# Patches' x from a pixel-major copy, centred by GpSimd, scaled after sampling

## The chip, the cores and the metric

The kernel runs on one core of one Trainium2 chip. The metric is the time of one execution on the device in microseconds (us). All data are float32.

## The reference

x is (8, 128, 64, 64). Two layers follow each other, each of the form x = x + f(gn(x)); gn takes mean and variance over groups of four channels. Layer 0 is a modulated deformable 3x3 convolution with dilation 2, layer 1 a spectral convolution (FFT, mix of the low modes, inverse FFT).

```python
def _L0_conv_ref(x, offset_w, offset_b, weight):
    om = _grouped_conv(x, offset_w, offset_b, DG)       # offsets and masks
    off = om[:, :DG * 2 * KK].reshape(B, DG, KK, 2, Ho, Wo)
    mask = jax.nn.sigmoid(om[:, DG * 2 * KK:]).reshape(B, DG, KK, Ho, Wo) * 2.0
    ...
    val = _bilinear_gather(xg, py, px) * mask[:, :, None]
    w = weight.reshape(Co, DG, Cg, KK)
    return jnp.einsum('bgckhw,ogck->bohw', val, w)

x = x + _L0_conv_ref(_gn(x), L0_conv_offset_w, L0_conv_offset_b, L0_conv_weight)
x = x + _L1_conv_ref(_gn(x), ...)
```

Sampling is linear in gn(x) = (x - mean) * rs, where mean and rs = (variance + 1e-5)^-0.5 belong to a channel; outside of the image the sampled value is zero.

## The kernel before

Layer 0 (build_l0) goes through the eight images; images 0 to 5 are a loop with one body, 6 and 7 are written out. While image b is sampled, image b+1 is prepared (prep), and the statistics of image b+2 are taken (ahead). An image has TILES = 9 steps; step t samples a band of eight rows, and convolves the band before.

Normalized x of an image is there twice. In SBUF, channels on partitions, with a margin (xpad; ScalarE's normalize, L289): the offset convolution reads it (maps_tap, L608). In DRAM, pixels first (xnt, the "xn_scratch" of the profile): from there patches of 8 rows by 4 columns are loaded, pixels on partitions (load_patch, L201), and TensorE samples by multiplying a patch with hat weights (sample, L594). The way into DRAM, for each of NCH = 8 chunks of 512 pixels:

- order_x (L270): GpSimd copies the chunk of xpad into xn in the order of columns modulo 4.
- turn_x (L635): TensorE transposes xn in four pieces into the PSUM bank x_ps.
- x_turned (L323): ScalarE copies x_ps into one of four stage buffers.
- store_turned (L211): SyncE stores the stage buffer into xnt.

In step t of image b, TensorE does: sample(b, t); turn_x(b+1, t); then turn_weights(b, t+1, k) for the nine taps (L647) by turns with conv(b, t-1, k) (L660, L663, L664). Step 0 (first_step) has the offset convolution of image b+1's upper half (maps_tap), turns 7, turn_x, turn 8, and sort_maps (L619); step 8 (last_step) the lower half, with the statistics' small matmuls (group_mean L671, group_variance L675), and no turn_x. conv's first tap waits for ScalarE's copies of all values sampled in this step (s_v0), and for VectorE's of the step before (s_v1).

ScalarE: upper_values (L299) copies the six groups of a step's sampled values (upper four rows of each band) out of two alternating PSUM banks into val; then x_turned; then weights_turned (L329). maps_bias (L306) adds the offsets' bias. VectorE: lower_values (L442) copies the lower rows; measure (L408, bn_stats of image b+2, steps 4 to 7); hats (L460 to L467) and weights (L475, outer products) for later steps; at the end the band with the residual (L525). In step 8 moments (L419 to L425), variance (L429), shift (L435) work out an image's mean and rs. SyncE issues all loads and stores in one list; each step begins when sampling is done: load_patch for step t+2, store_band (L191), store_turned, load_band (L186), and in step 3 load_x (L216) of image b+2. An order written out by hand sets all of this; nothing is planned by costs.

Image 0 has a start of its own, in which its eight turn_x lie between normalizations, maps and sortings, and group_mean(1) after them.

The lines around the turn of x in a common step:

```python
            def turn_x(n, c):
                pe.wait_ge(s_xn, PRIME + NCH * n + c + 1)
                pe.wait_ge(s_xe, PRIME + NCH * n + c)
                for a in range(4):
                    ins = pe.transpose(x_ps[:, 128 * a:128 * a + 128], xn[c % 2][:, 128 * a:128 * a + 128], ident[:])
                ins.then_inc(s_xt, 1)
```

## Time and profile before

| | |
|---|---|
| median of 3 runs | 2293.56 us (2291.0 to 2296.76) |
| the profiled execution | 2294.17 us, span 2292.4 us |
| TensorE busy | 2066.2 us (90%) |
| VectorE busy | 1335.7 us (58%) |
| ScalarE busy | 922.5 us (40%) |
| GpSimd busy | 120.2 us (5%) |
| layer 0 | from the start to about 1430 us |

The profile is of one execution. Busy time of TensorE is modelled at the ends of its pipelined matmuls, so that two neighbours overlap a little in the timeline (start, duration); distances are best taken from start to start. A number in brackets at the end of a timeline's line is the idle time of the engine ahead of it, and what ended it. L635 is line 635 of the kernel before.

### The profile page before, as it was taken

Reading aid. Unit: us, or ns where it says so; the run is one execution under the profiler, and the core shown is the slowest. Engines: PE = TensorE matmul, PEld = TensorE weight load, DVE = VectorE, ACT = ScalarE, POOL = GpSimd, SP = SyncE. Lnnn points to the kernel's source line nnn. Section 1 sums busy time; section 2 is a strip of 40 time slices with the busy share of each in tenths; the row PEclk is TensorE's granted clock in tenths of the full one; section 3 lists DMA queues with packets and bytes.
Section 4 is the critical chain, followed back from the end, with each engine's and each line's share of the span. In section 5 each row is a group of like instructions: output and inputs, shape, how many; then the busy total and the mean of one; then the engine's idle time right before and its main releaser. Section 6 shows DMA issues by size and latency. Waiting matters only on the chain. (4 is left out here: it accounts for less than half of the span.)

```text
span 2292.4 us, 67603 instructions
## 1 busy us (share of the span) xinstructions
PE 2066.2 (90%) x28293; PEld 1614.4 (70%) x28293; DVE 1335.7 (58%) x2000; ACT 922.5 (40%) x1765; POOL 120.2 (5%) x98
## 2 busy tenths in 40 slices
PE   5799999999999999999999999897787777877788
PEld 2577677677677677677677676886676666666688
DVE  4686586586586586587586672574434344333434
ACT  2454454454454454454554443541222222222243
POOL 3100100100100010010110000000000000000000
PEclk9899999999999999999999999899989999999999
DMA  5153253253253253253243331639999999999988
GB/s 176 48 148 93 67 147 93 66 148 93 69 145 93 65 148 94 64 147 97 70 108 93 75 95 55 258 136 418 414 401 408 413 416 414 418 402 413 414 338 330
DMA packets 112645, 463.68 MB, mean 202 GB/s; under 512 B 12784, under 2 KB 46832, under 8 KB 63728
## 3 DMA queue, kind: packets, MB, share of 16 engines
q1 hardware_dynamic: 110064, 442.66, 55.1%
q0 software_dynamic: 2304, 16.78, 1.8%
q8 instruction: 241, 3.95, 0.7%
q14 instruction: 36, 0.29, 0.0%
HBM read 408.79 MB, written 50.59 MB: 200 GB/s over the span
## 5 line engine op out<-in xcount | busy, mean ns | idle before, releaser
L329 ACT ACTIVATE samp<-turn_ps 128x512 f32<-128x512 f32 x624 | 350.5, 597 | 252.0 <-PE turn_ps L647 251.7
L475 DVE TENSOR_TENSOR outer<-rowh,near 128x768 f32<-128x768 f32 (+1 forms) x448 | 354.5, 851 | 158.0 <-PE turn_ps L647 157.9
L647 PEld LDWEIGHTS turn_ps<-table_ident,outer 128*128 128x128 f32 x2496 | 289.4, 142 | 154.3 <-issue 93.2
L1273 PE MATMUL l_ps<-pool,xin 128*16 128x128 f32 x8192 | 273.4, 278 | 137.3 <-DMA pool<-wspec 111.8
L594 PE MATMUL v_ps<-samp,patch 64*64 64x144 f32 x9248 | 346.7, 286 | 26.7 <-DVE val L442 11.3
L299 ACT ACTIVATE val<-v_ps 128x432 f32<-128x432 f32 (+2 forms) x432 | 212.7, 499 | 375.2 <-PE v_ps L594 370.9
L594 PEld LDWEIGHTS v_ps<-samp,patch 64*64 64x64 f32 x9248 | 289.1, 133 | 89.2 <-issue 85.7
L647 PE MATMUL turn_ps<-table_ident,outer 128*128 128x128 f32 x2496 | 347.2, 276 | 0.9 <-ACT samp L329 0.7
L1273 PEld LDWEIGHTS l_ps<-pool,xin 128*16 128x16 f32 x8192 | 209.1, 98 | 187.4 <-DMA pool<-wspec 121.3
L442 DVE COPY val<-v_ps 128x432 f32<-128x432 f32 (+1 forms) x384 | 218.9, 581 | 104.4 <-PE v_ps L594 88.6
L663 PE MATMUL conv_ps<-val,wcv 128*128 128x384 f32 (+1 forms) x768 | 270.4, 433 | 0.0
L1190 DVE COPY xin<-l_ps 128x512 f32<-128x512 f32 x128 | 88.6, 692 | 301.8 <-PE l_ps L1273 170.0
L660 PE MATMUL conv_ps<-val,wcv 128*128 128x512 f32 x384 | 196.3, 596 | 0.5 <-issue 0.5
L664 PEld LDWEIGHTS conv_ps<-val,wcv 128*128 128x128 f32 x768 | 145.1, 189 | 62.2
L664 PE MATMUL conv_ps<-val,wcv 128*128 128x128 f32 (+1 forms) x768 | 187.8, 326 | 0.0
L1148 ACT ACTIVATE xin<-l_ps 128x256 f32<-128x256 f32 x128 | 49.2, 384 | 287.0 <-PE l_ps L1309 283.9
L608 PE MATMUL v_ps<-xpad,wof 64*32 64x512 f32 x2304 | 144.4, 610 | 4.1 <-ACT xpad L289 1.5
L270 POOL COPY xn<-xpad 128x512 f32<-128x512 f32 x64 | 95.0, 1492 | 762.2 <-PE x_ps L635 539.2
L663 PEld LDWEIGHTS conv_ps<-val,wcv 128*128 128x128 f32 x768 | 125.8, 190 | 7.6 <-issue 0.5
L525 DVE TENSOR_TENSOR band<-conv_ps,band 128x512 f32<-128x512 f32 x64 | 44.3, 692 | 125.1 <-PE conv_ps L664 125.1
L1157 ACT ACTIVATE slots<-l_ps 128x512 f32<-128x512 f32 x64 | 62.7, 1066 | 134.0 <-PE l_ps L1326 134.0
L462 DVE SCALAR_TENSOR_TENSOR near<-near 128x1152 f32<-128x1152 f32 x64 | 105.0, 1641 | 2.2
(102 smaller groups left out, 2057.4 us busy)
## 6 DMA issues: line engine op xcount, KB each, us to landing
pool<-wspec SPq DMA_DIRECT2D x256, 1024.0 KB, 8.7
patch<-xn_scratch SPq DMA_DIRECT2D x272, 256.0 KB, 4.6
band<-x SPq DMA_DIRECT2D x64, 256.0 KB, 2.7
xn_scratch<-stage SPq DMA_DIRECT2D x64, 256.0 KB, 4.7
x_scratch<-band SPq DMA_DIRECT2D x64, 256.0 KB, 4.9
xin<-x_scratch SPq DMA_DIRECT2D x15, 1024.0 KB, 7.6
xraw<-x SPq DMA_DIRECT2D x7, 2048.0 KB, 8.5
pool<-x_scratch SPq DMA_DIRECT2D x12, 1024.0 KB, 8.7
```

Of the source, the lines that this page charges most:

```text
L299: act.activation(val[t % 2][:, k0:, 0:4, 12 * g:12 * g + n], v_ps[0][g % 2][:, 0:432].rearrange("p (k r c) -> p k r c", r=4, c=12)[:, k0:, ...
L329: act.activation(samp[:, :, 4 * k:4 * k + 4, 2 * (k % 3):2 * (k % 3) + W], turn_ps[bank(i, k)][:].rearrange("p (g r c) -> p g r c", g=DG, ...
L442: dve.tensor_copy(val[t % 2][:, :, 4:8, 12 * g:12 * g + n], v_ps[1][g % 2][:, 0:432].rearrange("p (k r c) -> p k r c", r=4, c=12)[:, :, :, ...
L462: dve.scalar_tensor_tensor(d[:], d[:], -1.0, d[:], ALU.mult, ALU.max).then_inc(s_abs, 1)
L475: return dve.tensor_tensor(dst, rows[:, :, :, None].to_broadcast([128, n, WIN, WIN]), cols[:, :, None, :].to_broadcast([128, n, WIN, WIN]) ...
L594: ins = pe.matmul(out[:, k0:, 4 * slot:4 * slot + 4], patch[t % 2][64 * h:64 * h + 64, j, CG * d:CG * (d + 1)], samp[64 * h:64 * h + 64, d ...
L608: ins = pe.matmul(off_ps[g][OMP * j:OMP * (j + 1), :], wof[CG * g:CG * (g + 1), k, :], xpad[CG * g:CG * (g + 1), at:at + 8, dx:dx + W], st ...
L647: ins = pe.transpose(turn_ps[bank(i, k)][:, 256 * g + 128 * j:256 * g + 128 * j + 128], src, ident[:])
L660: ins = pe.matmul(out, wcv[:, k, :], val[i][:, k, :, cols], start=(k == 0), stop=False)
L663: pe.matmul(out[:, 0:8 - n, :], wcv[:, k, :], val[i][:, k, n:8, cols], start=False, stop=False)
L664: ins = pe.matmul(out[:, 8 - n:8, :], wcv[:, k, :], val[1 - i][:, k, 0:n, cols], start=False, stop=(k == 8))
L1273: ins = pe.matmul(m_ps[n % 2][32 * j:32 * j + 2 * B, q * C:(q + 1) * C], xs[n % 2][:, k, (1 - r) * B:(3 - r) * B], wt[:, k % (NB // 2), r, :],
```

## The change

A copy of x laid out by pixels (xq) is made outside of the kernel and is one more input, with 256 KB for each chunk. SyncE loads a chunk of it into xn (load_pixels). GpSimd subtracts the channel means, spread over all partitions (mu), and writes the stage buffer (centre). order_x, turn_x and x_turned are gone. The scale rs is kept per channel and goes into the copies of sampled values (upper_values on ScalarE, lower_values on VectorE). Means get onto all partitions by a diagonal matrix on VectorE (diag) and a matmul with ones (spread_mean) in step 8. New waits: variance(n) waits for spread_mean and for all subtractions of the image before (mu is one buffer); keep_scale (step 8, first on VectorE) waits for the last upper copy of the image; centre waits for the loaded pixels and for the store of the chunk four before.

```diff
@@ -58,6 +58,12 @@
 
+def layout_pixels(x):
+
+    b = x.shape[0]
+    return np.ascontiguousarray(x.reshape(b, C, NCH, 4, 2, W // 4, 4).transpose(0, 2, 4, 6, 5, 3, 1)).reshape(b, NCH, 128, 4 * C)
+
+
 def layout_offsets(woff, boff):
...
@@ -108,6 +114,8 @@
 
+        ones, diag, mu, rs = sb("ones", [128, 128]), sb("diag", [128, 128]), sb("mu", [128, C]), sb("rs", [128, 1])
+
         turn_ps = [ps(f"turn_ps{i}") for i in range(2)]
...
@@ -122,13 +130,14 @@
         s_turn, s_ev = sem("bank_turned"), sem("bank_copied")
-        s_xn, s_xt, s_xe, s_xs = sem("x_ordered"), sem("x_turned"), sem("turned_x_copied"), [sem(f"turned_x_stored{i}") for i in range(4)]
+        s_xn, s_xe, s_xs = [sem(f"pixels_loaded{i}") for i in range(2)], sem("pixels_centred"), [sem(f"pixels_stored{i}") for i in range(4)]
+        s_dg, s_pm, s_mu, s_rs = sem("means_on_diagonal"), sem("means_spread"), sem("means_ready"), sem("scale_kept")
         s_patch = [sem(f"patch_loaded{i}") for i in range(2)]
         s_smp, s_v0, s_v1 = sem("values_sampled"), sem("upper_values_ready"), sem("lower_values_ready")
         s_conv, s_band = sem("conv_done"), sem("band_ready")
         s_bx, s_st = [sem(f"band_loaded{i}") for i in range(2)], [sem(f"band_stored{i}") for i in range(2)]
         s_fl, s_flp = sem("flag_step"), sem("flag_turned")
-        s_pass_sp, s_pass_pool, s_pass_pe = sem("passed_sync"), sem("passed_pool"), sem("passed_tensor")
+        s_pass_sp, s_pass_pool, s_pass_pe, s_pass_act = sem("passed_sync"), sem("passed_pool"), sem("passed_tensor"), sem("passed_scalar")
 
...
@@ -210,6 +219,11 @@
 
+            def load_pixels(n, c):
+                sp.wait_ge(s_xe, PRIME + NCH * n + c - 1)
+                sp.sem_inc(s_pass_sp, 1)
+                sp.dma_start(xn[c % 2][:], xq[bass.ds(n, 1), c].rearrange("a p f -> p (a f)")).then_inc(s_xn[c % 2], 16)
+
             def load_x(n):
...
@@ -226,6 +240,10 @@
                     store_turned(b + 1, t)
+                if prep and t < NCH - 1:
+                    load_pixels(b + 1, t + 1)
+                if ahead and t == NCH:
+                    load_pixels(b + 2, 0)
                 if 2 <= t < NCH:
...
@@ -237,12 +255,15 @@
 
+            load_pixels(0, 0)
+            load_pixels(0, 1)
             load_x(1)
             load_band(0, 0, 0)
             load_band(0, 1, 0)
             sp.wait_ge(s_edge, 16 * NEDGE)
             for c in range(NCH):
                 store_turned(0, c)
+                load_pixels(*divmod(c + 2, NCH)) if c + 2 <= NCH else None
                 if c < 2:
...
@@ -263,23 +285,24 @@
 
-            def order_x(n, c):
-                pool.wait_ge(s_norm, PRIME + NCH * n + c + 1)
-                pool.wait_ge(s_xt, PRIME + NCH * n + c - 1)
+            def centre(n, c):
+                if c == 0:
+                    pool.wait_ge(s_mu, n + 1)
+                pool.wait_ge(s_xs[c % 4], PRIME + 16 * (2 * n + c // 4))
+                pool.wait_ge(s_xn[c % 2], PRIME + 16 * (4 * n + c // 2 + 1))
                 pool.sem_inc(s_pass_pool, 1)
-                pool.tensor_copy(xn[c % 2][:].rearrange("p (e r k) -> p e r k", r=4, k=W // 4),
-                                 xpad[:, 2 + 8 * c:10 + 8 * c, 2:2 + W].rearrange("p e (k r) -> p e r k", r=4)).then_inc(s_xn, 1)
+                pool.tensor_tensor(stage[c % 4][:], xn[c % 2][:].rearrange("p (a c) -> p a c", c=C), mu[:, None, :].to_broadcast([128, 4, C]), ALU.subtract).then_inc(s_xe, 1)
 
             def step(b, t, prep, ahead):
                 if t < NCH and prep:
-                    order_x(b + 1, t)
+                    centre(b + 1, t)
                 if t == NCH and ahead:
                     root(b + 2)
 
             pool.wait_ge(s_pow, 1)
             root(0)
             for c in range(NCH):
-                order_x(0, c)
+                centre(0, c)
             root(1)
...
@@ -293,11 +316,14 @@
                 act.wait_ge(s_conv, PRIME + NCH * b + max(t - 1, 0))
+                if t == 0:
+                    act.wait_ge(s_rs, PRIME + b + 1)
+                    act.sem_inc(s_pass_act, 1)
                 for g in range(GROUPS):
                     n = min(12, PC - 12 * g)
                     act.wait_ge(s_smp, PRIME + 54 * b + 6 * t + g + 1)
                     act.activation(val[t % 2][:, k0:, 0:4, 12 * g:12 * g + n],
-                                   v_ps[0][g % 2][:, 0:432].rearrange("p (k r c) -> p k r c", r=4, c=12)[:, k0:, :, 0:n], ACT.Identity).then_inc(s_v0, 1)
+                                   v_ps[0][g % 2][:, 0:432].rearrange("p (k r c) -> p k r c", r=4, c=12)[:, k0:, :, 0:n], ACT.Identity, scale=rs[:, 0:1]).then_inc(s_v0, 1)
 
...
@@ -317,11 +343,6 @@
 
-            def x_turned(n, c):
-                act.wait_ge(s_xt, PRIME + NCH * n + c + 1)
-                act.wait_ge(s_xs[c % 4], PRIME + 16 * (2 * n + c // 4))
-                act.activation(stage[c % 4][:], x_ps[:].rearrange("p (a c) -> p a c", c=C), ACT.Identity).then_inc(s_xe, 1)
-
             def weights_turned(n, i, taps):
...
@@ -376,25 +393,19 @@
             act.wait_ge(s_const, 16 * NCONST)
-            act.wait_ge(s_zero, 3)
+            act.wait_ge(s_zero, 4)
             act.wait_ge(s_v, 6)
             for c in range(3):
                 normalize(0, c)
-            x_turned(0, 0)
             normalize(0, 3)
-            x_turned(0, 1)
             for c in range(4, NCH):
                 normalize(0, c)
             maps_bias(0, 0)
             for i in range(2):
                 maps_sorted(0, 0, i)
-            x_turned(0, 2)
-            x_turned(0, 3)
             maps_bias(0, 1)
             for i in range(2):
                 maps_sorted(0, 1, i)
-            for c in range(4, NCH):
-                x_turned(0, c)
             act.wait_ge(s_edge, 16 * NEDGE)
...
@@ -418,6 +429,7 @@
                 dve.wait_ge(s_v, v + 3)
+                dve.tensor_scalar(diag[:], ident[:], gs[:, 0:1], None, ALU.mult).then_inc(s_dg, 1)
                 dve.tensor_tensor(gs[:, 1:2], mv[:, 0:1], gs[:, 0:1], ALU.subtract).then_inc(s_fx, 1)
...
@@ -426,21 +438,32 @@
                 dve.wait_ge(s_pg, 2 * n + 2)
+                dve.wait_ge(s_pm, n + 1)
                 dve.tensor_scalar(gs[:, 3:4], x_ps[:, 1:2], 1e-5, None, ALU.add).then_inc(s_v, 1)
                 dve.tensor_scalar(gs[:, 7:8], gs[:, 0:1], -1.0, None, ALU.mult).then_inc(s_fx, 1)
+                dve.wait_ge(s_xe, PRIME + NCH * n)
+                dve.tensor_copy(mu[:], x_ps[:, 128:256]).then_inc(s_mu, 1)
 
             def shift(n):
                 dve.wait_ge(s_rt, n + 1)
                 dve.wait_ge(s_fx, 3 * n + 3)
                 dve.tensor_tensor(gs[:, 6:7], gs[:, 7:8], gs[:, 5:6], ALU.mult).then_inc(s_v, 1)
+
+            def keep_scale(n):
+
+                dve.wait_ge(s_v, 6 * n + 6)
+                if not (isinstance(n, int) and n == 0):
+                    dve.wait_ge(s_v0, PRIME + 54 * n)
+                dve.tensor_copy(rs[:], gs[:, 5:6]).then_inc(s_rs, 1)
+                dve.wait_ge(s_rs, PRIME + n + 1)
 
             def lower_values(b, t):
                 dve.wait_ge(s_conv, PRIME + NCH * b + max(t - 1, 0))
                 for g in range(GROUPS):
                     n = min(12, PC - 12 * g)
                     dve.wait_ge(s_smp, PRIME + 54 * b + 6 * t + g + 1)
-                    dve.tensor_copy(val[t % 2][:, :, 4:8, 12 * g:12 * g + n],
-                                    v_ps[1][g % 2][:, 0:432].rearrange("p (k r c) -> p k r c", r=4, c=12)[:, :, :, 0:n]).then_inc(s_v1, 1)
+                    dve.tensor_scalar(val[t % 2][:, :, 4:8, 12 * g:12 * g + n],
+                                    v_ps[1][g % 2][:, 0:432].rearrange("p (k r c) -> p k r c", r=4, c=12)[:, :, :, 0:n], rs[:, 0:1], None, ALU.mult).then_inc(s_v1, 1)
 
...
@@ -496,6 +519,8 @@
                     lower_values(b, t)
+                if prep and t == NCH:
+                    keep_scale(b + 1)
                 if ahead and t == NCH:
...
@@ -628,13 +654,6 @@
 
-            def turn_x(n, c):
-                pe.wait_ge(s_xn, PRIME + NCH * n + c + 1)
-                pe.wait_ge(s_xe, PRIME + NCH * n + c)
-                for a in range(4):
-                    ins = pe.transpose(x_ps[:, 128 * a:128 * a + 128], xn[c % 2][:, 128 * a:128 * a + 128], ident[:])
-                ins.then_inc(s_xt, 1)
-
             def turn_weights(n, i, k):
...
@@ -667,12 +686,15 @@
                 pe.wait_ge(s_v, 6 * n + 2)
-                pe.wait_ge(s_xe, PRIME + NCH * n)
                 pe.matmul(x_ps[:, 0:1], group[:], mv[:, 0:1], start=True, stop=True).then_inc(s_pg, 1)
 
             def group_variance(n):
                 pe.wait_ge(s_v, 6 * n + 4)
                 pe.matmul(x_ps[:, 1:2], group[:], gs[:, 2:3], start=True, stop=True).then_inc(s_pg, 1)
+
+            def spread_mean(n):
+                pe.wait_ge(s_dg, n + 1)
+                pe.matmul(x_ps[:, 128:256], ones[:], diag[:], start=True, stop=True).then_inc(s_pm, 1)
 
...
@@ -702,6 +723,7 @@
                         group_variance(b + 2)
+                        spread_mean(b + 2)
                 turn_weights(b + 1, 0, 3)
...
@@ -723,8 +745,6 @@
                 else:
-                    if prep:
-                        turn_x(b + 1, t)
                     turns = list(taps_turned(t + 1)) if t < NCH else []
...
@@ -740,23 +760,18 @@
             pe.wait_ge(s_const, 16 * NCONST)
-            pe.wait_ge(s_zero, 3)
+            pe.wait_ge(s_zero, 4)
             group_mean(0)
             group_variance(0)
-            turn_x(0, 0)
-            turn_x(0, 1)
+            spread_mean(0)
             maps(0, 0)
-            turn_x(0, 2)
             sort_maps(0, 0)
-            turn_x(0, 3)
             pe.wait_ge(s_om, PRIME + 2)
             maps(0, 1)
-            turn_x(0, 4)
             sort_maps(0, 1)
-            for c in range(5, NCH):
-                turn_x(0, c)
             group_mean(1)
             group_variance(1)
+            spread_mean(1)
             for k in range(TAPS):
```

## Rows read from the trace of the kernel before

**Rows 1.** The page: TensorE's busy tenths in 40 slices of the span.

```profile
PE   5799999999999999999999999897787777877788
```

**Rows 2.** Busy us (count) of PE, PEld, DVE, ACT, POOL, clock; step 6, image 5.

```profile
1053.90:1071.20 17.30, 17.11 (x207) 13.40 (x206) 10.86 (x15) 8.46 (x16) 0.00 (x0) 1.00 0.29 77
```

**Rows 3.** Timeline of TensorE, step 2 (start us, us, instruction, count [idle before]).

```profile
989.72 0.65 PE L635 MATMUL x_ps<-table_ident,xn 128*128 128x128 f32 x4
...
990.21 0.60 PE L647 MATMUL turn_ps<-table_ident,outer 128*128 128x128 f32 x4
...
990.65 1.02 PE L660 MATMUL conv_ps<-val,wcv 128*128 128x512 f32 x2
```

**Rows 4.** The same in the last image, which has no turn of x.

```profile
1303.41 0.66 PE L647 MATMUL turn_ps<-table_ident,outer 128*128 128x128 f32 x4
...
1304.04 1.10 PE L660 MATMUL conv_ps<-val,wcv 128*128 128x512 f32 x2
...
1320.44 0.65 PE L647 MATMUL turn_ps<-table_ident,outer 128*128 128x128 f32 x4
```

**Rows 5.** Timeline of ScalarE there.

```profile
1303.04 0.90 ACT L299 ACTIVATE val<-v_ps 128x432 f32<-128x432 f32 x2 [0.47 <-PE v_ps L594]
```

**Rows 6.** Groups of ScalarE by line and form (busy us, mean ns | idle before).

```profile
L323 ACT ACTIVATE stage<-x_ps 128x512 f32<-128x512 f32 x64 | 38.4, 600 | 13.9 <-PE x_ps L635 13.9
...
L306 ACT ACTIVATE om<-v_ps,bof 128x512 f32<-128x512 f32 x32 | 20.3, 683 | 49.2 <-PE v_ps L608 49.2
```

**Rows 7.** Timeline of step 0, TensorE, then ScalarE.

```profile
964.15 3.19 PE L619 MATMUL v_ps<-select,om 128*128 128x216 f32 x16
...
962.83 1.27 ACT L306 ACTIVATE om<-v_ps,bof 128x512 f32<-128x512 f32 x2 [2.30 <-PE v_ps L608]
```

**Rows 8.** Timeline of TensorE, step 8 of image 6.

```profile
1258.68 2.35 PE L594 MATMUL v_ps<-samp,patch 64*64 64x96 f32 x44 [0.17 <-ACT val L299]
```

**Rows 9.** Timeline of VectorE, step 8 of image 5.

```profile
1107.67 1.90 DVE L475 TENSOR_TENSOR outer<-rowh,near 128x384 f32<-128x384 f32 x3 [6.96 <-PE turn_ps L647]
```

**Rows 10.** Timeline: VectorE without and beside GpSimd; last, GpSimd without VectorE beside it.

```profile
1028.32 1.36 DVE L462 SCALAR_TENSOR_TENSOR near<-near 128x1152 f32<-128x1152 f32 x1
...
974.30 2.18 DVE L462 SCALAR_TENSOR_TENSOR near<-near 128x1152 f32<-128x1152 f32 x1
...
1025.13 1.17 POOL L270 COPY xn<-xpad 128x512 f32<-128x512 f32 x1 [15.24 <-PE x_ps L635]
```

**Rows 11.** The page: DMA issues (count, KB each, median us to landing).

```profile
band<-x SPq DMA_DIRECT2D x64, 256.0 KB, 2.7
...
xn_scratch<-stage SPq DMA_DIRECT2D x64, 256.0 KB, 4.7
...
xraw<-x SPq DMA_DIRECT2D x7, 2048.0 KB, 8.5
```

**Rows 12.** Timeline of VectorE, step 4 of image 4, then steps 1 and 4 of 5.

```profile
864.31 0.69 DVE L525 TENSOR_TENSOR band<-conv_ps,band 128x512 f32<-128x512 f32 x1 [1.00 <-PE conv_ps L664]
...
865.23 0.61 DVE L442 COPY val<-v_ps 128x432 f32<-128x432 f32 x1 [0.23 <-PE v_ps L594]
...
984.96 0.69 DVE L525 TENSOR_TENSOR band<-conv_ps,band 128x512 f32<-128x512 f32 x1 [0.94 <-PE conv_ps L664]
...
1025.74 1.29 DVE L408 BATCH_NORM_STATS2 stats<-xraw 128x6 f32<-128x512 f32 x2 [0.81 <-DMA xraw<-x]
```

**Rows 13.** Timeline of the start: SyncE, TensorE, VectorE.

```profile
28.24 0.33 SPq L216 DMA_DIRECT2D xraw<-x  x1
...
38.90 2.42 SPq L201 DMA_DIRECT2D patch<-xn_scratch  x4
...
63.63 0.56 PE L671 MATMUL x_ps<-mv,table_group 128*128 128x1 f32 x2 [0.78 <-ACT stage L323]
...
83.47 5.24 PE L594 MATMUL v_ps<-samp,patch 64*64 64x144 f32 x88 [7.43 <-DVE val L442]
...
65.64 0.16 DVE L429 TENSOR_SCALAR gs<-x_ps 128x1 f32<-128x1 f32 x1 [0.68 <-PE x_ps L675]
```

More of the change, by code:

```diff
@@ L78, in select_offsets, with build_l0 @@
     return sel.reshape(128, DG, QUARTER * OMC)
-def build_l0(nc, x, wofp, bofp, wconv, c_hat, c_select, c_group, c_ident, c_fw, c_fh, c_ih, c_iw, tables, xnt, x1, fint, B):
+def build_l0(nc, x, xq, wofp, bofp, wconv, c_hat, c_select, c_group, c_ident, c_fw, c_fh, c_ih, c_iw, tables, xnt, x1, fint, B):
     with ExitStack() as ctx:
@@ L165, in _ @@
         def _(sp):
-            for s in (s_norm, s_off, s_om, s_ot, s_cp, s_sig, s_turn, s_ev, s_xn, s_xt, s_xe, s_smp, s_v0, s_v1, s_conv, s_band, s_near, s_abs, s_min, s_hat,
-                      *s_out, *s_xs, *s_patch, *s_st):
+            for s in (s_norm, s_off, s_om, s_ot, s_cp, s_sig, s_turn, s_ev, s_xe, s_rs, s_smp, s_v0, s_v1, s_conv, s_band, s_near, s_abs, s_min, s_hat,
+                      *s_out, *s_xn, *s_xs, *s_patch, *s_st):
                 sp.sem_inc(s, PRIME)
@@ L256, in _ @@
             pool.memset(power[:], -0.5).then_inc(s_pow, 1)
+            pool.memset(ones[:], 1.0).then_inc(s_zero, 1)
             pool.memset(xpad[:], 0.0).then_inc(s_zero, 1)
@@ L335, in first_rows @@
                 act.wait_ge(s_off, PRIME + 2 * n)
-                act.wait_ge(s_xt, PRIME + NCH * n)
                 for c in range(5):
@@ L343, in first_step @@
                 weights_turned(b, 1, (7,))
-                x_turned(b + 1, 0)
                 weights_turned(b, 1, (8,))
@@ L365, in step @@
                 else:
-                    if prep:
-                        x_turned(b + 1, t)
                     if t < NCH:
@@ L540, in _ @@
             dve.wait_ge(s_const, 16 * NCONST)
-            dve.wait_ge(s_zero, 3)
+            dve.wait_ge(s_zero, 4)
             moments(0)
@@ L544, in _ @@
             shift(0)
+            keep_scale(0)
             hats(0, 0)
@@ L690, in first_step @@
                 turn_weights(b, 1, 7)
-                turn_x(b + 1, 0)
                 turn_weights(b, 1, 8)
@@ L725, in step @@
                 else:
-                    if prep:
-                        turn_x(b + 1, t)
                     turns = list(taps_turned(t + 1)) if t < NCH else []
@@ L1442, in _, with build @@
                 ins.then_inc(s_o, 1)
-def build(nc, B, x, woff, boff, wofp, bofp, wconv, wspec, c_hat, c_select, c_gsel, c_gpos, c_grow, c_group, c_ident,
+def build(nc, B, x, xq, woff, boff, wofp, bofp, wconv, wspec, c_hat, c_select, c_gsel, c_gpos, c_grow, c_group, c_ident,
           c_fw, c_fh, c_ih, c_iw, out):
@@ L1451, in build @@
         with nc.sbuf_tensor("fint", [1, 1], I32) as fint:
-            build_l0(nc, x, wofp, bofp, wconv, c_hat, c_select, c_group, c_ident, c_fw, c_fh, c_ih, c_iw, tables, xnt, x1, fint, B)
+            build_l0(nc, x, xq, wofp, bofp, wconv, c_hat, c_select, c_group, c_ident, c_fw, c_fh, c_ih, c_iw, tables, xnt, x1, fint, B)
             build_general(nc, fint, x, woff, boff, wconv, c_gsel, c_gpos, c_grow, c_group, c_ident, x1, B)
@@ L1472 @@
         "x": np.ascontiguousarray(np.asarray(x).reshape(B, C, PIX)),
+        "xq": layout_pixels(np.asarray(x)),
         "woff": woff, "wofp": wofp, "bofp": bofp,
```

## Prediction

> **What bounds the kernel now.** I read the page's slices first: TensorE is busy nine tenths and more up to about slice 24 of 40 [rows 1]; that is the first layer, which ends near 1430 us. The second layer behind it isn't touched. The page's chain of waits ends in the last store and is of no use here, so I went to the busy time by step and to the timelines. An image takes 172 us in nine steps; one of steps 1 to 7 takes 17.30 us, TensorE busy for 17.11 of them, VectorE for 10.9 there (up to 15 in others), ScalarE for 8.5, at the full granted clock [rows 2]. What shortens TensorE's list shortens the image, unless another engine's wait comes out in the gap. The reader is to see in the timelines which wait that is.
>
> **What is removed.** 64 times: four transposes of x (turn_x), their eviction by ScalarE, a reordering copy by GpSimd. From the start of one turn_x to that of the next instruction it is 0.49 us (989.72 to 990.21) [rows 3]. Eight turns lie in the start, 56 in the image loop (7 of them in a step 0). The naive gain is 56 x 0.49 = 27 us, 1.2%.
>
> **Why most of it doesn't come through.** turn_x stands between sampling and the first tap of the convolution, and that tap waits until ScalarE has copied out this step's last sampled values (upper_values, s_v0 in conv). The last image has no turn_x and shows what is left: turn of weights at 1303.41, first tap at 1304.04, so 0.63 us [rows 4] for a turn that takes 0.44 (990.21 to 990.65) when nothing is awaited [rows 3]. ScalarE's last two copies end at 1303.04 + 0.90 = 1303.94 [rows 5], and the tap starts 0.10 later. So a wait that turn_x hides now becomes the last one. The period without turn_x is 1320.44 - 1303.41 = 17.03 us [rows 4] against 17.30 [rows 2]: 0.27 gained per step, not 0.49.
> The change then makes just these copies longer: their scale is read from SBUF. No ScalarE copy with a scale alone is in the trace. The nearest rows are copies of 128x512 out of PSUM, 600 ns without an operand and 683 with a bias read from SBUF [rows 6]: +0.083. The last two copies would end 0.09 later if the second starts when its matmuls are done, 0.17 if it has to wait for the first; it starts about when the first leaves, so I take 0.12. Gain: 0.27 - 0.12 = 0.15 by the period; by the distance from sampling's end to the first tap, 0.93 now (989.72 to 990.65) [rows 3], it is 0.93 - 0.63 - 0.12 = 0.18. I take 0.17. Steps 1 to 7 of seven images: 49 x 0.17 = **+8.3 us** (49 x 0.10 = 5 at one end, 49 x 0.30 = 15 if the operand is free, at the other). In the last image the longer copies cost 7 x 0.1 = **-0.7**.
>
> **Step 0.** The sorting of the maps starts at 964.15, when ScalarE's two biased copies end (962.83 + 1.27 = 964.10) [rows 7]. turn_x lies in front of it under this wait, which doesn't move: **0** (at most 7 x 0.49 = 3).
>
> **Step 8.** There was no turn_x. Sampling is held by ScalarE's copy for 0.17 us once [rows 8]; with copies 0.09 longer and two buffers I count 0.1 at every second group, 2 per image, 8 images: **-1.6** (0 to -3). Two things are new. spread_mean on TensorE (128 columns) has no row; below, a quarter of turn_x's place, 0.12, above, all of it, 0.49 [rows 3]; f32 data need more passes than one transpose, so 0.3 x 6 = **-1.8**. keep_scale on VectorE waits for ScalarE's last copy. Queued behind it are moments, hats, variance and the next weights, and for these TensorE waits; but moments has to wait for sampling and group_mean anyway, and VectorE later stands 6.96 us waiting for TensorE [rows 9]. The 0.3 to 0.8 us of keep_scale, diag and mu are covered by that: 0, and 0.8 x 6 if it weren't there.
>
> **VectorE against GpSimd.** They hold each other up. Hats' second operation takes 1.36 us, 2.18 with a reordering copy beside it; the copy alone takes 1.17 [rows 10]. So a copy costs VectorE 0.8. Today it lies in hats in steps 1 to 3, and in step 4 beside the statistics, where it costs 0.1. In the new order SyncE issues load_pixels behind four patch loads, store_band and store_turned, some 5 us after sampling; it lands 2.7 us (as a band load) to 4.7 us (as a store) after that [rows 11]; so the subtraction starts 8 to 10 us after sampling, in the outer products. In steps 1 to 3 one block takes the other's place: 0. Step 4 has the least slack: VectorE idles 1.00 us before the band is added and 0.23 before the first lower copy [rows 12]. 1.23 - 0.17 (shorter step) - 0.8 + 0.1 leaves 0.36. But x of the image after next has been 0.81 too late there once [rows 12], and it is wanted earlier now with 256 KB more on the queue. I take **-1.5**, 0.25 x 6 (0 to -6).
> A GpSimd subtraction of two inputs at this size isn't in the trace. Below: the copy's 1.17. Above: both inputs read one after the other, 2.3. I take 1.2, as the copy reads a scattered pattern and the subtraction a plain one. The Trainium skill (GPSIMD Engine Reference, "Elementwise — side-by-side cycle accounting") has 4.5 us for a two-input add of 2048 elements, so 1.1 us for 512 as an estimate. Its page SBUF — State Buffer ("Who interferes with whom") says that a VectorE instruction with two SBUF inputs and a GpSimd one that reads SBUF shut each other out wholly; by it the block would be the whole 1.1, and step 4 would have 0.3 less slack.
>
> **Cheap edits.** The lower copies on VectorE become a multiplication by an operand in SBUF; bounded by ScalarE's +0.083 [rows 6], and below by 0. No tap of steps 1 to 7 waits for this step's lower copies, and sampling takes 0.9 us a group against 0.61 of a copy [rows 12]: 0. SyncE gets one more issue a step, in front of load_band, which waits about 4 us for store_band's landing anyway: 0, and load_x behind it isn't later. Without that cover it were 0.4 us, on no engine's path.
>
> **The start.** TensorE stands 7.43 us until 83.47 for VectorE, whose chain begins with variance(1) at 65.64; that hangs on group_mean(1) at 63.63, which stood behind eight turn_x [rows 13]. In the new kernel variance(1) waits instead for all eight subtractions of image 0 (s_xe), and these for pixel loads that SyncE issues by turns with stores and patch loads. load_x(1) was issued at 28.24 and the patch loads behind store 0's landing at 38.90, four of them in 2.42 us [rows 13]. Without turns between the normalizations I put load_x at 25.7 and these patch loads at 36.4 to 38.8; store 1 lands at 44; its patch loads end at 46.7; then pixel loads 4 and 5 land at 52, 6 and 7 at 57.5 to 59 (2.7 to 4.7 each [rows 11]); subtraction 7 ends at 59 to 61. Variance(1) at 60 in place of 65.6, diag and mu cost 0.5: **+5** (0 if the loads queue 5 us longer; +8 if each lands in 2.7).
>
> **Sum.** 8.3 - 0.7 + 0 - 1.6 - 1.8 - 1.5 + 5 = +7.7 us. The profiled execution took 2294.17 us (span 2292.4): 2286.5. It stands 0.6 above the median of the three runs, 2293.56; against that it is 2285.9. I say 2286.
>
> **Rivals.**
> A. The whole turn comes through, because the first tap doesn't really wait for ScalarE: 27 + 5 - 4 = 28 us, 2266. The 0.63 of the last image speaks against it. Chance 0.07.
> B. The subtraction holds VectorE so long that it becomes the bound in steps 1, 2 and 4, and the kernel gets slower. A subtraction of D blocks D - 0.4. Slack in step 1: 0.94 + 0.23 [rows 12] - 0.2 + 0.8 (the block in hats gone) = 1.8; step 2 alike, step 4 1.1. At D = 2.3: 0.1 + 0.1 + 0.8 per image, 6 us in six, gain nearly used up, 2291. At D = 3.3: 1.1 + 1.1 + 1.8 and 0.4 in step 3, 4.4 x 6 = 26 us less the 1.5 already counted, 2311. Slower by D = 2.6 or more. For it: two reads in place of one; against: the copy's 1.17 with the more scattered pattern. Chance 0.10 of no gain by it, 0.08 of slower.
> C. The pixel loads are awaited: the start brings nothing (2291), and x comes a microsecond later in step 4 (5 more, 2296). For it: the 0.81 above. Chance 0.18.
> D. That the change doesn't do what it says: 0.01; the lines take the means off before and multiply by the scale after sampling, which is linear.
>
> **How the numbers follow.** The forecast (2279 to 2291) has 0.56. A measurement of this kernel can tell about 0.3%, 6.9 us, from no change; the border, 2286.7, runs through the forecast. Faster: A and 0.40 of the forecast; same: its other 0.16, the first part of B and nearly all of C (0.15); slower: the second part of B and the worst of C. That makes 0.47, 0.41, 0.12. The range goes from 2275 (operand free +6, start +8) to 2299 (C, and B up to D = 2.6).
>
> **What the profile after would show.** ScalarE's copy of 128x432 at 0.62 us (0.53 now) and TensorE waiting for it ahead of the first tap, 0.75 us after the turn of weights; steps 1 to 7 at 17.1 us, step 4 the longest; step 0 as long as now; a subtraction of 1.2 us and longer outer products beside it; variance(1) near 60 us; the second layer unchanged. I am wrong above all if the subtraction takes over 2 us, if the scale costs ScalarE nothing, or if the start waits for pixels beyond 65 us.

## The result, and the profile after

The changed kernel takes 2308.45 us (median of 6 runs, 2304.47 to 2312.97), the kernel before beside it 2294.5 (6 runs, 2291.0 to 2300.38): ratio 1.0061, 95% interval 1.0042 to 1.008. It is slower, where 2286 was forecast, and outside the range. The profiled execution took 2307.26 us, with a span of 2305.5 against 2292.4.

Layer 0 ends at 1440.18 in place of 1429.46 (start of the same small matmul behind it). Distances from the start of one sampling to that of the next give where the 10.7 us come from:

| part | before | after | times | us | forecast, us |
|---|---|---|---|---|---|
| start, to step 1 of image 0 | 106.87 | 104.94 | 1 | -1.9 | -5 |
| step 0, images 1 to 6 | 23.59 | 23.65 | 6 | +0.4 | 0 |
| steps 1 to 7, images 0 to 6 (mean) | 17.148 | 17.195 | 49 | +2.3 | -8.3 + 1.5 |
| step 8, images 0 to 6 (mean) | 27.99 | 28.86 | 7 | +6.1 | +3.4 |
| last image | | | | +1.9 | +0.7 |
| from the last sampling on | 13.08 | 15.11 | 1 | +2.0 | 0 |

The +1.5 of the forecast is what VectorE was to lose to GpSimd. Layer 1, whose code is the same in all kernels, takes 862.9 and 865.3 us; over all profiled kernels it takes 861 to 875. The page after, first busy time, then groups (busy us, mean ns | idle before), then DMA issues:

```profile
PE 2054.6 (89%) x28053; PEld 1592.4 (69%) x28053; DVE 1354.8 (59%) x2024; ACT 925.3 (40%) x1701; POOL 125.0 (5%) x99
...
L294 POOL TENSOR_TENSOR stage<-xn,mu 128x512 f32<-128x512 f32 x64 | 99.7, 1559 | 927.7 <-issue 578.4
...
xn<-xq SPq DMA_DIRECT2D x64, 256.0 KB, 5.1
```

The work taken off TensorE is gone from the list (2054.6 us busy against 2066.2), and still the time grew: TensorE waits more, and in some stretches runs at a lower clock (last section). The copies of sampled values by form (out of PSUM into val), before and then after:

```profile
L442 DVE COPY val<-v_ps 128x432 f32<-128x432 f32 x320 | 194.3, 608 | 103.2 <-PE v_ps L594 88.6
L299 ACT ACTIVATE val<-v_ps 128x432 f32<-128x432 f32 x320 | 169.9, 531 | 323.1 <-PE v_ps L594 320.9
```

```profile
L465 DVE TENSOR_SCALAR val<-v_ps,rs 128x432 f32<-128x432 f32 x320 | 213.4, 668 | 104.8 <-PE v_ps L620 96.0
L325 ACT ACTIVATE val<-v_ps,rs 128x432 f32<-128x432 f32 x320 | 198.7, 621 | 312.8 <-PE v_ps L620 301.1
```

VectorE's takes 668 ns in place of 608, ScalarE's 621 in place of 531. TensorE's waits in sampling that ended with a VectorE copy, before and then after (us in total, times, longest):

```profile
PE v_ps L594 <- DVE val L442: 11.3, 10, 7.4
```

```profile
PE v_ps L620 <- DVE val L465: 31.6, 96, 11.3
```

The longest of each, 7.4 and 11.3 us, lies in the start; the others rose from 3.9 us in 9 waits to 20.3 in 95. A common step after, TensorE's timeline (image 5, step 3), which answers to [rows 3]:

```profile
1006.01 1.70 PE L620 MATMUL v_ps<-samp,patch 64*64 64x144 f32 x48
1007.90 1.70 PE L620 MATMUL v_ps<-samp,patch 64*64 64x144 f32 x48 [0.19 <-DVE val L465]
1009.78 1.46 PE L620 MATMUL v_ps<-samp,patch 64*64 64x144 f32 x40 [0.18 <-DVE val L465]
1011.17 0.66 PE L666 MATMUL turn_ps<-table_ident,outer 128*128 128x128 f32 x4
1011.87 1.13 PE L679 MATMUL conv_ps<-val,wcv 128*128 128x512 f32 x2
...
1013.71 1.03 PE L679 MATMUL conv_ps<-val,wcv 128*128 128x512 f32 x2
```

And ScalarE's beside it:

```profile
1010.81 1.01 ACT L325 ACTIVATE val<-v_ps,rs 128x432 f32<-128x432 f32 x2 [0.52 <-PE v_ps L620]
1011.86 0.60 ACT L350 ACTIVATE samp<-turn_ps 128x512 f32<-128x512 f32 x1
```

Before, the sampling ahead of [rows 3] ran through:

```profile
984.74 5.05 PE L594 MATMUL v_ps<-samp,patch 64*64 64x144 f32 x136
```

The step was 17.30 and is 17.35. turn_x is gone: -0.49. Sampling takes 5.16 (1006.01 to 1011.17) in place of 4.98 (984.74 to 989.72 before), with two waits for the copies that empty its two PSUM banks: +0.18 (the two waits are 0.37 in brackets, but from start to start only 0.18 is added). From the turn to the first tap it is 0.70 in place of 0.44: +0.26. From there to the second tap 1.84 in place of 1.73: +0.11. Together +0.06, by the steps +0.05.

### The profile page after: what moved, and what is told of

The parts are those of the page before. It is cut to its first block and busy times, and to the rows that moved or that the text cites. A ratio compares the mean times of both kernels' runs of the same rounds, so it can differ in the third digit from the quotient of the medians.

```text
span 2305.5 us, 67132 instructions
## 1 busy us (share of the span) xinstructions
PE 2054.6 (89%) x28053; PEld 1592.4 (69%) x28053; DVE 1354.8 (59%) x2024; ACT 925.3 (40%) x1701; POOL 125.0 (5%) x99
## 5 line engine op out<-in xcount | busy, mean ns | idle before, releaser
L498 DVE TENSOR_TENSOR outer<-rowh,near 128x768 f32<-128x768 f32 (+1 forms) x448 | 363.2, 870 | 135.7 <-PE turn_ps L666 135.7
L325 ACT ACTIVATE val<-v_ps,rs 128x432 f32<-128x432 f32 (+2 forms) x432 | 247.3, 588 | 362.7 <-PE v_ps L620 350.5
L465 DVE TENSOR_SCALAR val<-v_ps,rs 128x432 f32<-128x432 f32 (+1 forms) x384 | 241.4, 641 | 105.2 <-PE v_ps L620 96.4
L1205 DVE COPY xin<-l_ps 128x512 f32<-128x512 f32 x128 | 88.5, 692 | 301.1 <-PE l_ps L1288 177.7
L679 PE MATMUL conv_ps<-val,wcv 128*128 128x512 f32 x384 | 202.8, 614 | 3.6 <-issue 0.6
L294 POOL TENSOR_TENSOR stage<-xn,mu 128x512 f32<-128x512 f32 x64 | 99.7, 1559 | 927.7 <-issue 578.4
L1188 DVE COPY xin<-l_ps 128x512 f32<-128x512 f32 x64 | 61.3, 1030 | 69.6 <-PE l_ps L1312 69.6
```

Of the source, the lines that this page charges most:

```text
L294: pool.tensor_tensor(stage[c % 4][:], xn[c % 2][:].rearrange("p (a c) -> p a c", c=C), mu[:, None, :].to_broadcast([128, 4, C]), ALU.subtr ...
L325: act.activation(val[t % 2][:, k0:, 0:4, 12 * g:12 * g + n], v_ps[0][g % 2][:, 0:432].rearrange("p (k r c) -> p k r c", r=4, c=12)[:, k0:, ...
L465: dve.tensor_scalar(val[t % 2][:, :, 4:8, 12 * g:12 * g + n], v_ps[1][g % 2][:, 0:432].rearrange("p (k r c) -> p k r c", r=4, c=12)[:, :, ...
L498: return dve.tensor_tensor(dst, rows[:, :, :, None].to_broadcast([128, n, WIN, WIN]), cols[:, :, None, :].to_broadcast([128, n, WIN, WIN]) ...
L679: ins = pe.matmul(out, wcv[:, k, :], val[i][:, k, :, cols], start=(k == 0), stop=False)
```

## The experiments

Three theories stood at first. T: the operand makes the copies longer on both engines, and TensorE waits for VectorE's in sampling and for ScalarE's ahead of the first tap. R1: not the copies, but something else of the change (subtraction, pixel loads, SyncE's order). R2: ScalarE's copies are all of it, ahead of the first tap and in step 8. The ratios are to the kernel before, run beside each group of experiments. In the measured distances below "step" is one of steps 2 to 6 of an image with statistics, before 17.30, after 17.35.

**ScalarE's copies without the scale.** The changed kernel leaves out the scale of the upper values.

```diff
-  act.activation(val..., v_ps[0]..., ACT.Identity, scale=rs[:, 0:1])
+  act.activation(val..., v_ps[0]..., ACT.Identity)
```

> The changed kernel, but ScalarE's copies of sampled values are plain again (the scale of the upper values is left out of the computation). Theory T (the operand read from SBUF makes both engines' copies of sampled values the last wait: ScalarE's for the first tap and in step 8, VectorE's in sampling): ScalarE's 128x432 copy falls from 0.62 to 0.53 us; first tap 0.57 to 0.63 us after the turn of weights (0.68 to 0.75 in the changed kernel); step 8 shorter by 0.4 us; the waits for VectorE's copies stay; 49 x 0.1 + 8 x 0.4 = 8 us less, about 2300. Rival R1 (the pixel loads and GpSimd's subtraction slow VectorE and the queues, the copies don't matter): no change, 2308. Rival R2 (ScalarE's copies are all of it): 14 us less, 2294.

2292.85 us, ratio to the kernel before 0.9989 (0.9973 to 1.0006); step 17.16. The whole loss is gone with one engine's operand: that is R2's number (2294) and not T's (2300). ScalarE's copy is at 530 ns again. Sampling has no bracketed wait left:

```profile
1011.55 5.14 PE L620 MATMUL v_ps<-samp,patch 64*64 64x144 f32 x136
```

It takes 5.07 from start to start (the next instruction starts at 1016.62). VectorE's longer copy by itself is worth 0.10 a step (17.16 against 17.06, below).

**VectorE's copies without the scale.** The changed kernel leaves out the scale of the lower values.

```diff
-  dve.tensor_scalar(val..., v_ps[1]..., rs[:, 0:1], None, ALU.mult)
+  dve.tensor_copy(val..., v_ps[1]...)
```

> The changed kernel, but VectorE's copies of sampled values are plain again (the scale of the lower values is left out of the computation). Theory T: VectorE's copy falls from 0.67 to 0.61 us, TensorE's waits for it in sampling (31.6 us in 96 cases) go back to about 11 us, sampling in steps 1 to 7 from 5.3 to 5.0 or 5.1 us: 49 x 0.15 to 0.3 = 7 to 15 us less, 2294 to 2301, with ScalarE's share left. Rival R1: no change, 2308. Rival R2: no change either, since only ScalarE matters.

2303.25 us, 1.0038 (1.002 to 1.0057); step 17.35 as after. T had expected 2294 to 2301 and shorter steps, and missed. The waits in sampling are still there, and now bear ScalarE's name:

```profile
PE v_ps L620 <- ACT val L325: 20.0, 107, 0.3
```

So ScalarE's longer copy holds sampling by itself; with both, VectorE's came last in the profile. The two overlap and don't add up, and T had put the waits in sampling down to the wrong engine. The time that fell all the same lies outside steps 1 to 7; I did not follow it.

**Both without it.**

> The changed kernel, but both copies of sampled values are plain again (the scale is left out of the computation). Theory T: the period of steps 1 to 7 is that of the last image before the change, 17.03 us, so 49 x 0.3 + image 7's 7 x 0.24 + step 8's 8 x 0.4 = 20 us less than the changed kernel: 2288. Rival R1: 2308.

2284.29 us, 0.9954 (0.9938 to 0.997); step 17.06, mean of steps 1 to 7 16.927. TensorE, image 5:

```profile
1008.87 5.05 PE L620 MATMUL v_ps<-samp,patch 64*64 64x144 f32 x136
1013.85 0.66 PE L666 MATMUL turn_ps<-table_ident,outer 128*128 128x128 f32 x4
1014.43 1.12 PE L679 MATMUL conv_ps<-val,wcv 128*128 128x512 f32 x2
```

Sampling is at 4.98 without a wait, turn to tap at 0.58, tap to tap at 1.84 still: that part is the wait that turn_x had hidden. R1 falls: nothing but the scale was left out, and 24 us against the changed kernel are back, more than the 20 that T gave. The rest of the change gains 0.24 a step, as the last image had said (0.27).

**The kernel before with an operand of ones in both copies.** Ones leave the values as they are.

```diff
+  one = sb("one", [128, 1])                      # memset to 1.0
-  ... ACT.Identity)
+  ... ACT.Identity, scale=one[:, 0:1])
-  dve.tensor_copy(val..., v_ps[1]...)
+  dve.tensor_scalar(val..., v_ps[1]..., one[:, 0:1], None, ALU.mult)
```

> The kernel before, but both copies of sampled values multiply by an operand in SBUF that is one everywhere. Theory T: the turn of x still covers ScalarE's last copy ahead of the first tap, but sampling waits for VectorE as in the changed kernel and step 8 gets longer: 49 x 0.2 to 0.35 + 8 x 0.4 = 13 to 20 us more than before, 2307 to 2314. Rival R1: no change, 2294. Rival R2: step 8's part alone, 3 us more, 2297.

2312.92 us, 1.0068 (1.0034 to 1.0101); step 17.48:

```profile
998.82 1.70 PE L596 MATMUL v_ps<-samp,patch 64*64 64x144 f32 x48
1000.71 1.70 PE L596 MATMUL v_ps<-samp,patch 64*64 64x144 f32 x48 [0.19 <-DVE val L444]
1002.59 1.46 PE L596 MATMUL v_ps<-samp,patch 64*64 64x144 f32 x40 [0.18 <-DVE val L444]
1003.98 0.66 PE L637 MATMUL x_ps<-table_ident,xn 128*128 128x128 f32 x4
```

The same two waits, +0.18 (998.82 to 1003.98 is 5.16). turn_x still covers the wait ahead of the tap, so only the sampling part shows in a common step. R2, which had 3 us for step 8 here and nothing else, falls as the whole explanation: 0.18 a step is 8.8 us in 49. The time is within T's 2307 to 2314, though not all of it by T's steps: the runs spread from 2305 to 2324, the profiled one is the slowest, and three of its steps 8 have a sixth with a granted clock of 0.54, 0.75 and 0.77.

**The first tap's wait moved to the fourth, on the changed kernel.** The taps 0 to 2 of steps 1 to 7 read only rows of the step before, so that they need not wait for this step's copies.

```diff
                 if k == 0:
                     ...                            # s_band
-                    pe.wait_ge(s_v0, PRIME + 54 * b + 6 * m + 12)
+                    pe.wait_ge(s_v0, PRIME + 54 * b + 6 * m + 6)
                     ...                            # s_v1
+                if k == 3:
+                    pe.wait_ge(s_v0, PRIME + 54 * b + 6 * m + 12)
```

> The changed kernel; the convolution waits for ScalarE's last copy of this step ahead of its fourth tap instead of its first (the first three read only the step before). Theory T: the first tap follows the turn of weights after 0.44 us instead of 0.68 to 0.75, and nothing else is late at the fourth tap; 49 x 0.24 + 7 x 0.3 = 14 us less than the changed kernel, 2294. Rival R3 (the waits in sampling and in step 8 are all that the scale costs, since ScalarE evicts the weights a little later anyway): under 3 us less, 2305 to 2308.

2282.75 us, 0.9961 (0.9945 to 0.9977); step 17.04, mean 16.869, 0.33 less than after:

```profile
992.74 1.70 PE L620 MATMUL v_ps<-samp,patch 64*64 64x144 f32 x48 [0.19 <-DVE val L465]
994.62 1.46 PE L620 MATMUL v_ps<-samp,patch 64*64 64x144 f32 x40 [0.18 <-DVE val L465]
996.01 0.66 PE L666 MATMUL turn_ps<-table_ident,outer 128*128 128x128 f32 x4
996.50 1.02 PE L681 MATMUL conv_ps<-val,wcv 128*128 128x512 f32 x2
```

The waits in sampling are as before the edit; the tap now starts 0.49 behind the turn, and the second 1.73 behind the first (996.50 to 998.23). So the part ahead of the tap was 0.21 + 0.11 a step. It brought 26 us in place of the 14 expected: 16 in steps 1 to 7 (12 expected), 2.4 at the end, which took 12.75 (after: 15.11), 2.4 in steps 8, 1.8 in the start. R3 (2305 to 2308) falls.

**The same on the kernel before.**

```diff
                 if k == 0:
                     ...                            # s_band
-                    pe.wait_ge(s_v0, PRIME + 54 * b + 6 * m + 12)
+                    pe.wait_ge(s_v0, PRIME + 54 * b + 6 * m + 6)
                     ...                            # s_v1
+                if k == 3:
+                    pe.wait_ge(s_v0, PRIME + 54 * b + 6 * m + 12)
```

> The kernel before, with the same later wait. Theory T: the turn of x covers that wait in seven images, so only the last image gains 7 x 0.19 = 1.3 us: 2294. Rival R4 (the wait costs something before the change too): 49 x 0.1 = 5 us less and more, 2290 or below.

2291.3 us, 0.9989 (0.9978 to 1.0001); steps of images 0 to 6 stay at 17.30, those of the last image go from 17.03 to 16.81. Only where no turn_x stands in front was the wait open: turn_x did cover it. R4 falls.

**The scale in the convolution's weights.** GpSimd multiplies the 128x1152 weights by rs once per image, in step 0, and both copies are plain. The next image's rs waits for this multiplication in place of ScalarE's copies.

```diff
+  def scale_weights(b):
+      pool.wait_ge(s_rs, PRIME + b + 1)
       ...
+      pool.wait_ge(s_conv, PRIME + NCH * b)
       ...
+      pool.tensor_scalar(wcs..., wcv..., rs[:, 0:1], None, ALU.mult).then_inc(s_ws, 1)
   ...
-  pe.matmul(out, wcv[:, k, :], ...)
+  pe.matmul(out, wcs[:, k, :], ...)               # first waits for s_ws
```

> The changed kernel, but the scale goes into the convolution's weights, once per image, by GpSimd in step 0, where no convolution runs; both copies of sampled values are plain again. Theory T: as with both copies plain, 2284 to 2286; GpSimd's multiplication of 128x1152 takes 2.5 to 3 us and falls where VectorE waits for TensorE anyway. Rival R5 (the multiplication holds VectorE or comes too late for the first tap of step 1): 7 x 1 us and more above that, 2292.

2284.38 us, 0.9971 (0.9954 to 0.9988), step 17.06: that of the plain copies, as T expected. GpSimd's multiplication takes 3.20 us. In the images it costs nothing that shows (step 0 23.39, with plain copies 23.38). In the start it does; GpSimd, then VectorE:

```profile
65.30 3.20 POOL L302 TENSOR_SCALAR wcs<-wcv,rs 128x1152 f32<-128x1152 f32 x1
```

```profile
66.00 3.48 DVE L490 TENSOR_TENSOR near<-omt,base 128x1152 f32<-128x1152 f32 x1
```

The same VectorE operation takes 1.35 in the changed kernel, and TensorE waits for VectorE's chain there. The start is 106.53 in place of 104.33 with plain copies, about those 2.1. Step 1 of image 0 comes at 106.52 and 105.38 in the two kernels below that keep this multiplication.

**That, with the later wait** (both diffs above).

> The scale in the convolution's weights and the wait for ScalarE's last copy ahead of the fourth tap. Theory T: now the whole turn of x comes through in steps 1 to 7: 49 x 0.22 more than with the scaled weights alone, 2274. Rival R6 (VectorE, with GpSimd beside it, is next in step 4 and holds the gain back there): 6 x 0.3 to 0.8 us of it missing, 2276 to 2279, and step 4 the longest of steps 2 to 6.

2276.21 us, 0.9926 (0.9908 to 0.9944); step 16.86. T had expected 2274, R6 (VectorE is next) 2276 to 2279, with step 4 the longest. R6 it is, one step later: step 5 of images 1 to 5 took 17.39, 17.12, 17.72, 18.02 and 17.04. VectorE ahead of the one of 18.02 (image 4):

```profile
841.97 1.29 DVE L426 BATCH_NORM_STATS2 stats<-xraw 128x6 f32<-128x512 f32 x2 [1.09 <-DMA xraw<-x]
...
847.41 6.44 DVE L505 TENSOR_TENSOR outer<-rowh,near 128x768 f32<-128x768 f32 x7
853.77 0.68 DVE L557 TENSOR_TENSOR band<-conv_ps,band 128x512 f32<-128x512 f32 x1
```

and TensorE:

```profile
855.11 3.25 PE L627 MATMUL v_ps<-samp,patch 64*64 64x144 f32 x88 [1.26 <-DVE val L472]
```

The statistics wait 1.09 us for x, outer products take 6.44 beside a subtraction (5.36 alone), the band comes without any idle time ahead, and TensorE waits 1.26. This is the mechanism that the prediction priced at 0.25 an image for step 4. It costs 3.0 us here in five images. It had struck single steps 5 before: 17.76 in the kernel with both copies plain, 17.83 and 17.64 with the scaled weights alone, and even 17.72 with VectorE's copies plain, each with a wait for x ahead of the statistics and outer products of 6.43. In the changed kernel no step 5 shows it (17.35 or 17.36 in images 0 to 5).

**The subtraction on a sixteenth.** The changed kernel with 32 of 512 columns subtracted; the rest of the patches' x is left at zero.

```diff
+  for s in stage: pool.memset(s[:], 0.0)...
   ...
-  pool.tensor_tensor(stage[c % 4][:], xn..., mu..., ALU.subtract)
+  pool.tensor_tensor(stage[c % 4][:, :, 0:8], xn...[:, :, 0:8], mu..., ALU.subtract)
```

> The changed kernel, but GpSimd subtracts in 32 of 512 columns only (the rest of the centred x is left out of the computation). Theory T (after the runs so far): what GpSimd takes from VectorE isn't awaited by TensorE in the changed kernel, so the outer products get shorter (5.4 us instead of 6.2 in a step) and the time stays, 2306 to 2308; only the start gets up to 2 us shorter. Rival B of the prediction (the subtraction holds VectorE and that makes the kernel slower): 5 us less and more, 2303 or below, with step 4 shorter than in the changed kernel.

2303.0 us, 1.0033 (1.0017 to 1.0049). Steps 1 to 7 don't move (17.187 and 17.195), so in the changed kernel nobody on the path waited for the subtraction there: rival B falls. The start is 4.7 us shorter (100.22), more than the 2 expected; so B's time (2303) came out, but not by B's steps, and T's (2306 to 2308) did not. In the start mu(1) still waits for the last subtraction, though the last four take 0.25 each now:

```profile
60.73 0.29 DVE L447 COPY mu<-x_ps 128x128 f32<-128x128 f32 x1 [4.32 <-POOL stage L296]
```

So it is the loads and stores of pixels that this wait hangs on, and not the length of the subtraction.

**x loaded before the patches of step 3** (on the kernel with scaled weights and later wait).

```diff
+                if ahead and t == 3:
+                    load_x(b + 2)
                 ...                                # the step's patch loads
-                if ahead and t == 3:
-                    load_x(b + 2)
```

> The kernel with the scale in the convolution's weights and the later wait; in step 3 SyncE issues the load of x of the image after next first, not last. Theory T: there the wait for x in step 4 (up to 1.1 us) together with GpSimd's subtraction in the outer products makes VectorE late for the third group of the next step; with x in time the steps of 17.1 to 18.0 us go back to 16.86, 3 us less: 2273. Rival R7 (the subtraction alone makes it late, or the patch loads behind the 2 MB are now awaited): no gain or slower, 2276 and more.

2273.94 us, 0.9908 (0.9884 to 0.9932), the fastest version here; T expected 2273. Against the kernel above it is not told apart by time (the intervals overlap); by the steps it is: step 5 of images 1 to 5 is 16.86 to 16.89, and VectorE idles 0.68 before the band again:

```profile
844.87 5.36 DVE L505 TENSOR_TENSOR outer<-rowh,near 128x768 f32<-128x768 f32 x7
850.91 0.69 DVE L557 TENSOR_TENSOR band<-conv_ps,band 128x512 f32<-128x512 f32 x1 [0.68 <-PE conv_ps L695]
```

## Why the prediction was wrong

**The step that failed** is the price of the longer copies in the sampling of steps 1 to 7, which I put at zero. For VectorE I gave a reason, "sampling takes 0.9 us a group against 0.61 of a copy"; for ScalarE, whose longer copy alone is enough (the run with VectorE's copies plain), the sum has no term there at all. Measured it is 0.18 a step, 8.8 us in 49. I compared a copy's length with the period of a group. But TensorE writes group g+2 into the bank of group g, so it goes on only when the copy of g has started, run and ended while group g+1 is written. VectorE's copies of a step, before and then after:

```profile
985.77 1.34 DVE L442 COPY val<-v_ps 128x432 f32<-128x432 f32 x2
```

```profile
1007.05 1.40 DVE L465 TENSOR_SCALAR val<-v_ps,rs 128x432 f32<-128x432 f32 x2 [0.24 <-PE v_ps L620]
```

In both the first copy starts 1.03 or 1.04 behind sampling (984.74 and 1006.01). Before, it ends about 0.61 later, at 986.38, and TensorE, which has written 48 of 136 matmuls by about 986.50 (an estimate, a share of the 4.98), goes on without a wait. After, it ends about 0.67 later, at 1007.72, and TensorE begins the third group at 1007.90. So with 531 and 608 ns it just fitted; with 621 and 668 TensorE waits 0.19 and 0.18. No run with a third bank or longer groups was made; that it is the alternation of two banks is read from these rows and from the names of the waits. I had applied the two-bank reasoning to step 8 only, where the row with 0.17 [rows 8] had shown me such a wait. ScalarE's +90 ns were sized right (83 forecast), and so was their price ahead of the tap, 0.12 (0.70 against 0.58 with plain copies).

The forecast was -7.7 and layer 0 became 10.7 longer, 18.4 apart: 8.8 are the waits in sampling, 3.1 the start, 2.7 step 8, 2.0 the end, 1.2 the last image, 0.4 step 0, and 1.8 the rest of steps 1 to 7, from which go the 1.5 of VectorE against GpSimd, which did not come.

Per step, with and without the operand, it is 17.35 against 17.06: 0.29. Over the mean of steps 1 to 7 it is 17.195 - 16.927 = 0.27, 13.1 us in 49, and with step 8 (28.86 against 28.29, 4.0 us in 7), step 0 (0.27, 1.6 in 6) and the end (2.0) that makes 20.7 us. The last image's seven steps add about 1.7 (0.24 each) and the start 0.6: 23.0 of the 23.3 by which layer 0 ends earlier in the kernel with plain copies (1416.89 and 1440.18).

The Trainium skill (ScalarE: Activation LUTs, "What ACT_TABLE_LOAD costs") puts a pointer operand of one value per partition at some 93 ns on ScalarE; 621 against 531 agrees.

**Point by point.**
- "0.27 gained per step, not 0.49", for the removed turns: right. Without operand the step is 17.06, 0.24 less. Rival A falls: the wait behind turn_x came out, as the last image of the kernel before with the later wait and the 0.58 to the tap show.
- The step's sum of -0.17 came out as +0.05: -0.24 for the turn (with the waits that it had hidden), +0.12 ahead of the tap, +0.18 in sampling.
- Step 0: 0 forecast, +0.06 measured. Without the operand it gains 0.2.
- Step 8: spread_mean was forecast at 0.3; it takes 0.30 (1102.74 to 1103.04), and with plain copies step 8 is 28.29 against 27.99. The operand was forecast at 0.2 and is 0.57, part of it clock: 0.40 in images 0 to 5, 1.58 in image 6, where the clock fell (below). keep_scale does wait for ScalarE, and costs nothing, since VectorE has idle time behind it:

```profile
1095.89 0.15 DVE L457 COPY rs<-gs 128x1 f32<-128x1 f32 x1 [3.50 <-ACT val L325]
...
1103.31 0.16 DVE L442 TENSOR_SCALAR gs<-x_ps 128x1 f32<-128x1 f32 x1 [1.85 <-PE x_ps L697]
```

- VectorE against GpSimd, -1.5 forecast: 0 in the changed kernel, whose steps 4 and 5 are as long as the others. The subtraction was sized right, 1.27 us alone (1.2 forecast), up to 2.35 beside VectorE.
- SyncE at 0: right in the steps; the pixel load lands after 5.1 us, a little above the 2.7 to 4.7 taken.
- Start: +5 forecast, +1.9 measured. VectorE, then GpSimd:

```profile
56.93 1.14 DVE L432 TENSOR_SCALAR diag<-table_ident,gs 128x128 f32<-128x128 f32 x1
57.99 0.15 DVE L433 TENSOR_TENSOR gs<-mv,gs 128x1 f32<-128x1 f32 x1
58.17 1.17 DVE L435 TENSOR_TENSOR gs<-gs 128x1 f32<-128x1 f32 x1
...
65.04 0.29 DVE L445 COPY mu<-x_ps 128x128 f32<-128x128 f32 x1 [3.90 <-POOL stage L294]
```

```profile
56.72 2.60 POOL L294 TENSOR_TENSOR stage<-xn,mu 128x512 f32<-128x512 f32 x2 [6.55 <-issue]
...
63.74 1.27 POOL L294 TENSOR_TENSOR stage<-xn,mu 128x512 f32<-128x512 f32 x1 [0.81 <-issue]
```

The last subtraction of image 0 ends at 65.01, where 59 to 61 was forecast, and mu(1) waits 3.90 for it: the first half of rival C, the pixel loads awaited in the start (the small subtraction above shows that they are it). It takes back part of what the missing turns gave. The first and third lines of VectorE are the block by GpSimd at work: the same operations took 0.29 and 0.16 in the kernel with the small subtraction, and 1.14 and 1.17 beside two full ones. One start varies by 1 to 2.6 us between profiles (104.28 and 106.87 for kernels that differ nowhere in it), so that of the 1.9 and the 4.7 only the sign of the second is safe.
- The end, 0 forecast: +2.0, of which 1.7 in six taps at a lower clock (below), which no step of the prediction had.

Left open: why one profile's layer 1 is up to 14 us longer than another's, and what of the 4.7 us of the small subtraction is spread between profiles.

## What to carry to other kernels

When an instruction that empties one of two alternating buffers gets longer, set the start, length and end of the copy against the time of the one group that is written meanwhile, not against the average period; here 60 to 90 ns on copies that just fitted cost 0.18 us a step. Work that is removed uncovers the wait under it: find that wait first, and if what it guards is read only later, move it (0.33 us a step here). A factor per channel is cheap where the fewest instructions touch it: on the weights, 3.2 us of GpSimd per image, against 12 longer copies in each step. Put it where VectorE isn't on the path, as it held VectorE up by 2.1 us in the start.
